# Five tables of 12,500 rows summed on chip for the late samples instead of gathered, and look-ups of 512 samples

## Chip, core and metric

One core of a Trainium2 chip. The metric is the time of one execution on the device in microseconds (us). Engines: PE is TensorE, DVE VectorE, ACT ScalarE, POOL GpSimd, SP the engine that issues most transfers.

## What is computed

A recommendation model's tower for 2048 samples with 39 fields. Each field's id picks a row of 64 numbers from its table; only the row's sum is used. There are 3 tables of 125,000 rows, 7 of 12,500 and 29 of 1000 or 1250.

```python
e = stack([tbl_f[ids[:, f]] for f in range(39)], axis=1)   # 2048 x 39 x 64
s = sum(e, axis=-1)                                        # 2048 x 39
z = s[:, ROW] * s[:, COL]                                  # 741 pairs
h = concatenate([z, dense_ctx], axis=1)                    # 2048 x 757
h = maximum(h @ W_top1 + b_top1, 0)                        # 512
h = maximum(h @ W_top2 + b_top2, 0)                        # 256
y = h @ W_top3                                             # 2048 x 1
```

## The kernel before

The samples lie as 128 partitions x 16 slots (T), sample = 16 x partition + slot. A step g works on two slots (256 samples), so there are 8.

**Gathers.** The 10 big tables (NG) are gathered by POOL, one indirect DMA for each slot and field: 20 a step, 160 in all, into `rows`, which holds two steps. The gathers of step g wait until `row_sums` has summed the rows of step g-2 on VectorE (L403).

**Look-ups.** The 29 small tables come as nine groups (NQ) of 3, 4 or 2 tables, one "piece" of 1 MB each (128 partitions x 32 rows of 64), through six slots of SBUF. VectorE sums them (`sum_half`, L362, 16 rows a time), but ScalarE those of groups 4 and 7, row by row (L634). `place`, `table_high`, `table_low` lay the sums out as a 128x128 table, split into a high and a low f32r part. An id is split into a first digit (id >> 5) and a second (id & 31). A look-up of one group for 256 samples (a "turn"): TensorE forms 1 - (digit - row)^2 for both digits (`select_inputs`, L751, two products), ScalarE's relu makes one-hots of it (L597), TensorE multiplies the table by the first digit's one-hot (`select`, L758, high and low), VectorE multiplies by the second digit's one-hot (`keep`, L391), and TensorE adds up each table's 32 rows with a matrix of ones (`collect`, L780, f32). 36 turns, for the samples of steps 0 to 3 (AHEAD = 4), run ahead of the steps; then steps 0 to 3 each look up nine groups for step g+4 (`look`, `keep_parts`, L397). The order in the turns is written out: `ON_VECTOR`, `ON_SCALAR`, `ROW_TURNS`, `W1_TURNS` say at which turn VectorE or ScalarE does what else.

**Steps.** Step g, for g = 0 to 6: TensorE computes the first layer of step g (72 products of 128x256, as high x high, high x low, low x high; `first_layer`, L839; the first 9 of them are done ahead, in `head`), transposes z of step g+1 (L815), the second layer (24 products), the last layer. ScalarE makes high parts (L643, L655) and VectorE low parts (L441, L456), and between them the row sums and pair products of step g+1 (`row_sums`, `double`, `pairs`, L433). Step 6 holds step 7 too, by rows and sample by sample (L829, L872). Every engine works through its instructions in order.

Of the kernel before, what the change touches and what calls it, by code (L numbers as in the profile page):

```python
# [31 lines left out]
P = 128  # L32
B = 2048
T = B // P
# [18 lines left out]
AHEAD = 4  # L53
# [16 lines left out]

def plan():

    gathered = sorted((f for f in range(NF) if VOCAB[f] > 1250), key=lambda f: VOCAB[f])
# [16 lines left out]
NQ = len(GROUPS)  # L90
ORDER = GATHERED + [f for group in GROUPS for f, _ in group]
F = NF - NG
KF = 4 * F + 1
BASE = [sum(len(g) for g in GROUPS[:q]) for q in range(NQ)]
LANES = P // AHEAD
ONE_AT = P - 1
assert F <= LANES and BASE[-1] + 4 <= LANES


def build(nc, ids, dense, tables, small_rows, coef, const, w1, w2, b2, w3, rows_of_2, out):  # L100
    f32 = mybir.dt.float32
    f32r = mybir.dt.float32r
    i32 = mybir.dt.int32
    ALU = mybir.AluOpType
# [3 lines left out]
    with ExitStack() as ctx:  # L108
# [9 lines left out]

        ids_sb = sb("ids_sb", [P, T, NF], i32)
        rows = sb("rows", [P, 2, TT, NG * D])  # L120
        digits = sb("digits", [P, T, 2 * F], i32)
        feat = sb("feat", [P, T, KF])
        featT = sb("featT", [P, T * P], f32r)
        coef_raw = sb("coef_raw", [P, NQ * 2 * P], mybir.dt.int16)
        coef_sb = sb("coef_sb", [P, NQ, 2, P], f32r)
        const_sb = sb("const_sb", [P, const.shape[1]])
        blocks = const_sb[:, 0:4 * NQ].rearrange("p (q j) -> p q j", j=4)
        windows = sb("windows", [P, 2 * P + 4])
        windows_r = sb("windows_r", [P, 2 * P + 4], f32r)
# [22 lines left out]
        h1_rows = sb("h1_rows", [P, TT, N1])  # L152
        h2_rows = sb("h2_rows", [P, 2, N2])
# [963 lines left out]
```

## Time and profile before

| | us |
|---|---|
| median of 3 runs (228.76 to 230.27) | 229.94 |
| profiled execution | 230.02 |
| its span on the chip | 228.2 |
| PE busy | 190.1 (83%) |
| POOL busy | 158.8 (70%) |
| DVE busy | 123.4 (54%) |
| ACT busy | 100.8 (44%) |

The span is from the first to the last instruction of the profiled execution. A busy PE counts overlapping matmuls, whose ends are modelled: the time that one costs in a stream is read from the distance of two starts.

### The profile page before, as it was taken

Reading aid. Unit: us, or ns where it says so; the run is one execution under the profiler, and the core shown is the slowest. Engines: PE = TensorE matmul, PEld = TensorE weight load, DVE = VectorE, ACT = ScalarE, POOL = GpSimd, SP = SyncE. Lnnn points to the kernel's source line nnn. Section 1 sums busy time; section 2 is a strip of 40 time slices with the busy share of each in tenths; the row PEclk is TensorE's granted clock in tenths of the full one; section 3 lists DMA queues with packets and bytes.
Section 4 is the critical chain, followed back from the end, with each engine's and each line's share of the span. In section 5 each row is a group of like instructions: output and inputs, shape, how many; then the busy total and the mean of one; then the engine's idle time right before and its main releaser. Section 6 shows DMA issues by size and latency. Waiting matters only on the chain.

```text
span 228.2 us, 3787 instructions
## 1 busy us (share of the span) xinstructions
PE 190.1 (83%) x1352; PEld 171.9 (75%) x1352; DVE 123.4 (54%) x221; ACT 100.8 (44%) x307; POOL 158.8 (70%) x169
## 2 busy tenths in 40 slices
PE   0659989999889999999999649999897029996993
PEld 0547556777689999999999649999897029995782
DVE  2289939998878745682764045742702053053315
ACT  2355999998443554553364212641412004221330
POOL 5777777777878777777777777777777777774000
PEclk9999999999999999999999967999999557999799
DMA  5999999161111111111111111111111111111000
GB/s 132 279 355 395 397 372 337 37 167 27 23 23 26 27 25 32 23 31 23 27 25 23 29 23 23 29 24 30 26 29 23 29 23 26 29 23 23 3 0 1
DMA packets 9170, 18.25 MB, mean 80 GB/s; under 512 B 3546, under 2 KB 4303, under 8 KB 8004
## 3 DMA queue, kind: packets, MB, share of 16 engines
q1 hardware_dynamic: 4036, 12.82, 16.5%
q0 software_dynamic: 5120, 5.25, 11.2%
q8 instruction: 8, 0.13, 0.2%
q14 instruction: 6, 0.05, 0.1%
HBM read 18.05 MB, written 0.01 MB: 79 GB/s over the span
## 4 chain that ended last, share of the span: by engine, by line
POOL 60%; issue 20%; PE 15%; DVE 2%; DMA 2%; ACT 0%
POOL rows L316 60%; PE h_ps L839 6%; PE h_ps L872 4%; DMA rows<-in_tbl,ids_sb 1%; PE zt_ps L815 1%; DMA ids_sb<-in_ids 1%; DVE z L433 1%; PE zt_ps L872 1%; PE sel_ps L839 1%; PE zt_ps L829 1%; PE sel_ps L872 1%; PE h_ps L969 0%; PE s_ps L889 0%; DVE s L403 0%; DVE h_lo L462 0%
## 5 line engine op out<-in xcount | busy, mean ns | idle before, releaser
L316 POOL DMA_INDIRECT rows<-in_tbl,ids_sb x160 | 157.7, 986 | 49.5 <-issue 48.5
L839 PE MATMUL h_ps<-zt_hi,w_hi 128*128 128x256 f32 x168 | 48.2, 287 | 1.1 <-DVE zt_lo L441 1.1
L839 PE MATMUL h_ps<-zt_lo,w_hi 128*128 128x256 f32 x168 | 47.7, 284 | 0.0
L839 PE MATMUL h_ps<-zt_hi,w_lo 128*128 128x256 f32 x168 | 47.6, 283 | 0.0
L597 ACT ACTIVATE onehot<-a_ps 128x512 fp32r<-128x512 f32 x54 | 32.4, 600 | 33.0 <-PE a_ps L751 27.8
L397 DVE TENSOR_TENSOR kept_parts<-onehot,sel_ps 128x512 fp32r<-128x512 f32 x36 | 24.8, 688 | 19.4 <-PE sel_ps L765 18.6
L839 PEld LDWEIGHTS h_ps<-zt_hi,w_hi 128*128 128x128 f32 x168 | 32.4, 193 | 1.7 <-DVE zt_lo L441 1.3
L839 PEld LDWEIGHTS h_ps<-zt_lo,w_hi 128*128 128x128 f32 x168 | 32.4, 193 | 0.0
L839 PEld LDWEIGHTS h_ps<-zt_hi,w_lo 128*128 128x128 f32 x168 | 32.3, 192 | 0.0
L403 DVE TENSOR_REDUCE s<-rows 128x640 f32 (+3 forms) x17 | 13.0, 775 | 35.6 <-DMA rows<-in_tbl,ids_sb 35.6
L751 PE MATMUL a_ps<-featT,coef_sb 117*128 (+1 forms) x108 | 25.7, 321 | 2.1 <-ACT onehot L597 1.1
L643 ACT ACTIVATE zt_hi<-zt_ps 128x512 fp32r<-128x512 f32 x20 | 11.7, 596 | 26.4 <-PE zt_ps L815 26.2
L815 PE MATMUL zt_ps<-ident,z 128*128 128x128 f32 x80 | 11.9, 289 | 13.5 <-DVE z L433 12.5
L751 PEld LDWEIGHTS a_ps<-featT,coef_sb 117*128 117x128 f32 x108 | 17.9, 200 | 6.2 <-ACT onehot L597 4.6
L815 PEld LDWEIGHTS zt_ps<-ident,z 128*128 128x128 f32 x80 | 9.8, 149 | 14.3 <-DVE z L433 12.9
L655 ACT ACTIVATE h_hi<-h_ps 128x512 fp32r<-128x512 f32 x14 | 8.4, 598 | 26.3 <-PE h_ps L839 26.3
L362 DVE TENSOR_REDUCE sums<-piece 128x16 f32<-128x1024 f32 x14 | 16.9, 1213 | 5.2 <-DMA piece<-in_small 5.2
L441 DVE TENSOR_TENSOR zt_lo<-zt_ps,zt_hi 128x512 fp32r<-128x512 f32 x20 | 13.6, 688 | 8.5 <-ACT zt_hi L643 8.5
L456 DVE SCALAR_TENSOR_TENSOR h_lo<-h_ps,h_hi 128x512 fp32r<-128x512 f32 x14 | 9.6, 686 | 13.2 <-ACT h_hi L655 13.2
L780 PE MATMUL s_ps<-kept,windows 128*128 128x256 f32 x54 | 16.3, 387 | 0.0
L634 ACT ACTIVATE piece<-piece 128x64 f32<-128x64 f32 x64 | 16.0, 271 | 0.0
L839 PE MATMUL h_ps<-h_hi,w_hi 128*128 128x256 f32 x52 | 15.9, 305 | 0.0
(117 smaller groups left out, 370.0 us busy)
## 6 DMA issues: line engine op xcount, KB each, us to landing
piece<-in_small SPq DMA_DIRECT2D x9, 1024.0 KB, 15.1
rows<-in_tbl,ids_sb POOLq DMA_INDIRECT x160, 2.4
piece<-in_w SPq DMA_DIRECT2D x2, 768.0 KB, 6.4
piece<-in_w SPq DMA_DIRECT2D x1, 512.0 KB, 3.8
coef_raw<-in_coef SPq DMA_DIRECT2D x1, 409.5 KB
ids_sb<-in_ids SPq DMA_DIRECT2D x1, 273.0 KB, 3.1
b_w_rows<-in_rows_of SPq DMA_DIRECT2D x1, 256.0 KB
dense_sb<-in_dense_ctx SPq DMA_DIRECT2D x1, 128.0 KB, 8.2
```

Source lines behind the costliest of these rows:

```text
L316: nc.gpsimd.indirect_dma_start(out=rows[:, slot, t, f * D:(f + 1) * D], out_offset=None, in_=tables[f], in_offset=bass.IndirectOffsetOnAxi ...
L362: nc.vector.tensor_reduce(sums[:, q, now], piece[:, n % PIECE_SLOTS, :].rearrange("p (r d) -> p r d", d=D)[:, now, :], axis=AX.X, op=ALU.a ...
L397: nc.vector.tensor_tensor(kept_parts[:, slot, :, :], onehot[:, slot, 1:2, :].bitcast(f32).broadcast_to((P, 2, NB)), sel_ps[:, :].rearrange ...
L403: nc.vector.tensor_reduce(s[:, bass.ds(g * TT + t, 1), first:last], rows[:, slot, t, first * D:last * D].rearrange("p (o f d) -> p o f d", ...
L441: nc.vector.tensor_tensor(zt_lo[:, part], zt_banks[banks, c][:, :], zt_hi[:, part].bitcast(f32), ALU.subtract).then_inc(zt_lo_made, 1)
L597: nc.scalar.activation(onehot[:, slot, :, :].rearrange("p a b -> p (a b)"), bank_[:, :], ACT.Relu).then_inc(onehot_made, 1)
L634: nc.scalar.activation(there, there, ACT.Copy, accum_out=sums[:, q, row:row + 1]).then_inc(row_summed, 1)
L751: last = nc.tensor.matmul(bank_[:, side * NB:(side + 1) * NB], coef_sb[0:KF, q, side, :], featT[0:KF, bass.ds(g * NB, NB)], start=True, st ...
L780: last = nc.tensor.matmul(to, window(q, windows, lane, lanes), kept[:, n % SEL_RING, :], start=(n == numbers[0]), stop=(n == numbers[-1]))
L815: last = nc.tensor.transpose(zt_banks[banks, c][:, (k * TT + t) * P:(k * TT + t + 1) * P], z[:, parity, t, (2 * c + k) * P:(2 * c + k + 1) ...
L839: last = nc.tensor.matmul(out_ap, lhs[a][:, k, m * P:(m + 1) * P], rhs[b][:, k * NB:(k + 1) * NB], start=(k == 0 and (a, b) == terms[0]), ...
L872: last = nc.tensor.matmul(out_ap, lhs[a][:, k * NB + t * P:k * NB + (t + 1) * P], rhs[b][:, k, :], start=(k == 0 and (a, b) == terms[0]), ...
```

## The change

- The gathered tables are ordered by size, and for step pairs 4-5 and 6-7 the last 3 and 5 of those with 12,500 rows aren't gathered: 20, 20, 20, 20, 14, 14, 10, 10 gathers a step. Those five tables are streamed whole instead (3.2 MB each, 20 "strips" through the piece slots), their row sums taken in steps 0 to 3 on VectorE (15 strips of 24 or 25 x 64) and ScalarE (5 x 24 rows), and looked up like a small group with first digit id & 127 (128 rows) and second digit id >> 7 (98 rows).
- A look-up covers 512 samples. Before the steps 27 turns look up 1536 samples; steps 0 to 4 do 4, 5, 3, 3 and 2.
- Only the first digit's one-hot is made by TensorE and ScalarE. The second digit is computed as a byte, written to DRAM, and read back repeated over 32 (or 98) partitions; `keep` compares it with the row's number and multiplies in one instruction.
- `collect` writes 32 partitions of one bank: each of the up to four look-ups uses its own group of 32 columns. `turn_back` folds the groups with a matrix.
- The coefficients are 69 rows instead of 117 and lie in the buffer of step 1's gathered rows, whose gathers wait for them. The steps are unrolled.

```diff
-AHEAD = 4
+AHEAD = 3
+STREAMED = (0, 0, 3, 5)
+STRIPS = ((0, 25), (25, 50), (50, 74), (74, STREAM_ROWS))
+STEP_UNITS = {0: [(u, 3) for u in range(0, 4)], 1: [(u, 3) for u in range(4, 9)],
+              2: [(NQ + i, 2) for i in range(STREAMED[2])],
+              3: [(NQ + i, 3) for i in range(3)], 4: [(NQ + i, 3) for i in range(3, STREAMED[3])]}
+VECTOR_STRIPS = {0: [(0, 0), (0, 1), (0, 2), (1, 0)], 1: [(1, 1), (1, 2), (2, 0), (2, 1), (2, 2)],
+                 2: [(3, 0), (3, 1), (3, 2)], 3: [(4, 0), (4, 1), (4, 2)]}
+SCALAR_STRIPS = {0: [0], 1: [1, 2], 2: [3], 3: [4]}
...
+            sp.wait_ge(low_digits_made, 1)
+            sp.dma_start(low_dram.rearrange("f (c b) -> (f c) b", b=QB), low_digits).then_inc(
+                low_written, 16)
+            load_piece(2)
+            sp.wait_ge(low_written, 16)
+            for q in range(NQ):
+                count = len(GROUPS[q])
+                sp.dma_start(low_spread[0:SMALL_LOW * count, q, :],
+                             low_dram[BASE[q]:BASE[q] + count, :].unsqueeze(1).broadcast_to(
+                                 (count, SMALL_LOW, T * P))).then_inc(low_in[q], 16)
+                if q == 0:
+                    load_piece(3)
+                if q == 2:
+                    load_piece(4)
+                if q == 4:
+                    load_piece(5)
...
+            for n in range(PIECE_SLOTS, NQ):
+                load_piece(n)
...
             def gather(g, slot, last_step=False):
+                count = gathered_columns(g)
                 for t in range(TT):
-                    for f in range(NG):
+                    for f in range(count):
...
-            gather(1, 1)
+            pool.wait_ge(coef_made, 2)
+            gather(1, 1)
...
+            def keep(n, bank_):
...
+                nc.vector.scalar_tensor_tensor(out=kept[0:count, n % KEPT_RING, :], in0=spread,
+                                               scalar=const_sb[0:count, own:own + 1], in1=bank_[0:count, :],
+                                               op0=ALU.is_equal, op1=ALU.mult).then_inc(kept_made, 1)
...
+                kept_of(0, 1)
+                strips_of(0, 1)
+                kept_of(1, 2)
+                strips_of(1, 2)
+                h1_low(g, 0)
+                row_sums(g + 1, 0)
+                kept_of(2, 3)
+                row_sums(g + 1, 1)
+                double(g + 1)
+                pairs(g + 1, nxt, 0)
+                pairs(g + 1, nxt, 1)
+                kept_of(3, 4)
+                strips_of(2, 3)
+                h1_low(g, 1)
+                kept_of(4, 5)
+                for c in range(3):
+                    zt_low(g + 1, nxt, c)
+                strips_of(3, len(mine))
+                if g in TABLES_IN_STEP:
+                    for i in TABLES_IN_STEP[g]:
+                        split_stream(i)
...
+                nc.tensor.matmul(bank_[:, :], coef_sb[0:KF, u, :], featT[0:KF, h * QB:(h + 1) * QB],
+                                 start=True, stop=True).then_inc(a_done, 1)
...
+                nc.tensor.matmul(looked_ps[group * LANES:(group + 1) * LANES, :],
+                                 const_sb[0:count, start:start + LANES], kept[0:count, n % KEPT_RING, :],
+                                 start=first, stop=last).then_inc(collected, 1)
```

SP's queue at the start of the program. Before, from the second transfer of ids (`piece` is a group of small tables, the last row W_top1):

```order
L271 DMA ids_sb<-in_ids 128x546
L272 DMA const_sb<-in_const 128x40
L285 DMA coef_raw<-in_coef 117x512
L292 DMA piece<-in_small 128x2048
L288 DMA coef_raw<-in_coef 117x1792
L292 DMA piece<-in_small 128x2048 x8
L298 DMA piece<-in_w 128x3x512 x2
```

Now, from the transfer of the low digits to DRAM to that of the last three pieces:

```order
L405 DMA low_dram<-kept 116x512
L392 DMA piece<-in_small 128x2048
L411 DMA low_spread<-low_dram 96x1x2048
L392 DMA piece<-in_small 128x2048
L411 DMA low_spread<-low_dram 96x1x2048 x2
L392 DMA piece<-in_small 128x2048
L411 DMA low_spread<-low_dram 96x1x2048 x2
L392 DMA piece<-in_small 128x2048
L411 DMA low_spread<-low_dram 128x1x2048 x3
L411 DMA low_spread<-low_dram 64x1x2048
L421 DMA high_dram<-high_digits 20x512
L392 DMA piece<-in_small 128x2048 x3
```

The nine pieces stood together; now the nine spreads stand among them, and all nine ahead of the last three pieces.

VectorE in a step, from the second row sum of the next step to the copy ahead of its pair products. Before (a step of the loop; ISA and REGISTER_ALU rows set registers):

```order
L403 TENSOR_REDUCE s<-rows 128x10
L396 ISA
L397 TENSOR_TENSOR kept_parts<-onehot,sel_ps 128x512
L396 REGISTER_ALU
L397 TENSOR_TENSOR kept_parts<-onehot,sel_ps 128x512
L454 ISA
L456 SCALAR_TENSOR_TENSOR h_lo<-h_ps,h_hi 128x512
L423 ISA
L425 ISA
L425 COPY s<-s 128x2x19
```

Now, in step 0, from its first keep to both pair products (x2):

```order
L586 SCALAR_TENSOR_TENSOR kept<-low_spread,const_sb,sel_ps 96x512
L557 TENSOR_REDUCE strip_sums<-piece 128x25
L586 SCALAR_TENSOR_TENSOR kept<-low_spread,const_sb,sel_ps 96x512
L557 TENSOR_REDUCE strip_sums<-piece 128x25
L646 SCALAR_TENSOR_TENSOR h_lo<-h_ps,h_hi 128x512
L592 TENSOR_REDUCE s<-rows 128x10
L586 SCALAR_TENSOR_TENSOR kept<-low_spread,const_sb,sel_ps 96x512
L592 TENSOR_REDUCE s<-rows 128x10
L615 COPY s<-s 128x2x19
L623 TENSOR_TENSOR z<-s 128x741 x2
```

Two sums of strips now stand ahead of `h_lo`, the row sums and the pair products.

## Rows read from the trace of the kernel before

**Rows 1.** The page's chain that ended last, by engine.
```profile
POOL 60%; issue 20%; PE 15%; DVE 2%; DMA 2%; ACT 0%
```

**Rows 2.** Timeline of three engines: start us, us, instruction [idle before, releaser].
```profile
10.73 2.35 DVE L362 TENSOR_REDUCE sums<-piece 128x16 f32<-128x1024 f32 x2 [4.52 <-DMA piece<-in_small]
13.18 0.29 DVE L373 TENSOR_TENSOR table<-sums,const_sb 128x128 f32<-128x128 f32 x1
...
15.84 1.22 DVE L362 TENSOR_REDUCE sums<-piece 128x16 f32<-128x1024 f32 x1 [0.64 <-DMA piece<-in_small]
...
55.60 0.42 DVE L391 TENSOR_TENSOR kept<-onehot,sel_ps 128x256 f32<-128x256 f32 x1 [0.16 <-PE sel_ps L758]
...
63.74 0.39 PE L839 MATMUL h_ps<-zt_hi,w_hi 128*128 128x256 f32 x1 [1.11 <-DVE zt_lo L441]
...
208.07 0.95 POOL L316 DMA_INDIRECT rows<-in_tbl,ids_sb  x1 [0.30 <-issue]
...
209.35 0.75 DVE L403 TENSOR_REDUCE s<-rows 128x9 f32<-128x576 f32 x1 [3.24 <-DMA rows<-in_tbl,ids_sb]
```

**Rows 3.** Waits: engine and line, whom it waited for: us, times, longest.
```profile
DVE s L403 <- DMA rows<-in_tbl,ids_sb: 35.6, 7, 11.0
```

**Rows 4.** Stretches: us, busy PE, PEld, DVE, ACT, POOL (instructions), clock, DMA share, GB/s.
```profile
20.00:30.00 10.00, 9.33 (x51) 6.68 (x50) 8.78 (x19) 9.14 (x56) 7.56 (x9) 1.00 1.02 396
80.00:90.00 10.00, 10.00 (x88) 9.98 (x86) 4.49 (x8) 4.75 (x13) 7.56 (x9) 1.00 0.14 28
180.00:190.00 10.00, 2.87 (x14) 2.87 (x15) 4.30 (x7) 1.20 (x2) 7.56 (x9) 0.50 0.12 23
```

**Rows 5.** Timeline of ScalarE: the copies of y that end steps 3 and 4.
```profile
153.42 0.17 ACT L704 ACTIVATE y<-h_ps 128x2 f32 x1 [0.43 <-PE h_ps L969]
...
167.93 0.17 ACT L704 ACTIVATE y<-h_ps 128x2 f32<-128x2 f32 x1 [1.14 <-PE h_ps L969]
```

**Rows 6.** The chain that ended last, in order of time: start us, us, what.
```profile
194.44 0.96 PE h_ps L969 x8
195.40 8.23 PE h_ps L839 x69
...
204.34 0.44 PE zt_ps L829 x4
...
209.22 2.31 issue
211.53 0.96 PE zt_ps L829 x4
...
212.92 4.66 PE h_ps L872 x15
...
218.01 2.10 PE h_ps L872 x9
```

**Rows 7.** The page's DMA queues: packets, MB, share of 16 engines.
```profile
q1 hardware_dynamic: 4036, 12.82, 16.5%
q0 software_dynamic: 5120, 5.25, 11.2%
```

**Rows 8.** Groups of VectorE instructions by line: count | busy, mean ns | idle before.
```profile
L397 DVE TENSOR_TENSOR kept_parts<-onehot,sel_ps 128x512 fp32r<-128x512 f32 x36 | 24.8, 688 | 19.4 <-PE sel_ps L765 18.6
...
L362 DVE TENSOR_REDUCE sums<-piece 128x16 f32<-128x1024 f32 x14 | 16.9, 1213 | 5.2 <-DMA piece<-in_small 5.2
...
L433 DVE TENSOR_TENSOR z<-s 128x741 f32 (+3 forms) x18 | 14.7, 842 | 0.2
```

**Rows 9.** Timeline of ScalarE in its row sums, one table row each.
```profile
22.26 0.24 ACT L634 ACTIVATE piece<-piece 128x64 f32<-128x64 f32 x1
...
22.50 0.24 ACT L634 ACTIVATE piece<-piece 128x64 f32<-128x64 f32 x1
```

**Rows 10.** Timeline of TensorE: the two passes of a collect, then the next product.
```profile
42.08 0.59 PE L780 MATMUL s_ps<-kept,windows 128*128 128x256 f32 x2
42.32 0.59 PE L751 MATMUL a_ps<-featT,coef_sb 117*128 117x256 f32 x2
```

More of the change, by code:

```diff
@@ L90, with streamed_column, gathered_columns, unit_lane @@
 NQ = len(GROUPS)
+NU = NQ + X
 ORDER = GATHERED + [f for group in GROUPS for f, _ in group]
 F = NF - NG
-KF = 4 * F + 1
+LOOK = NG - X
+NL = NF - LOOK
+KF = 2 * NL + 1
 BASE = [sum(len(g) for g in GROUPS[:q]) for q in range(NQ)]
[L95 to L100, printed above, removed]
+ONE_AT = LANES - 1
+assert all(VOCAB[f] == 12500 for f in GATHERED[LOOK:])
+assert F <= LANES
+def streamed_column(i):
+    return NG - 1 - i
+def gathered_columns(g):
+    return NG - STREAMED[g * TT // QT]
+def unit_lane(u):
+    return BASE[u] if u < NQ else streamed_column(u - NQ) - LOOK
+def unit_rows(u):
+    return SMALL_LOW * len(GROUPS[u]) if u < NQ else STREAM_ROWS
+STEP_UNITS = {0: [(u, 3) for u in range(0, 4)], 1: [(u, 3) for u in range(4, 9)],
[4 more added lines that the diff above has]
+SCALAR_STRIPS = {0: [0], 1: [1, 2], 2: [3], 3: [4]}
+TABLES_IN_STEP = {0: [0], 1: [1, 2], 2: [3], 3: [4]}
+def build(nc, ids, ids_T, dense, tables, small_rows, stream_rows, coef, const, w1, w2, b2, w3, rows_of_2, out):
     f32 = mybir.dt.float32
@@ L672, in step @@
                 h1_high(g, 1)
+                hots(4, 5)
                 if late:
                     zt_high_of(0)
[L675 to L685 removed]
+                else:
+                    for c in range(3):
+                        zt_high(g + 1, nxt, c)
@@ new lines, in select, with collect @@
+            def select(n, bank_):
+                u, _ = units[n]
+                count = unit_rows(u)
+                for half in range(2):
+                    part = table[:, u, half, 0:count] if u < NQ else stream_table[:, u - NQ, half, :]
+                    last = nc.tensor.matmul(bank_[0:count, :], part, onehot[:, n % HOT_RING, :],
+                                            start=(half == 0), stop=(half == 1))
+                last.then_inc(sel_done, 1)
+            def collect(n, group, first, last):
+                u, _ = units[n]
+                start = ((SMALL_WINDOW if u < NQ else STREAM_WINDOW) + ONE_AT - unit_lane(u))
+                count = unit_rows(u)
+                nc.tensor.matmul(looked_ps[group * LANES:(group + 1) * LANES, :],
+                                 const_sb[0:count, start:start + LANES], kept[0:count, n % KEPT_RING, :],
+                                 start=first, stop=last).then_inc(collected, 1)
@@ L922, in step @@
                     first_layer(n // 2, n % 2)
-                    if n > 1:
-                        look(n - 2)
-                late = not looking and g + 2 == STEPS
-                apart = late
-                if more and not late:
+                    if n in (1, 3, 5):
+                        look((n - 1) // 2)
+                if not late:
                     pe.wait_ge(z_made, TT * (g + 2))
@@ L931, in step @@
                     transpose_z(g + 1, nxt, 1, nxt)
-                look(6)
+                look(3)
                 pe.wait_ge(w2_split, 1)
```

763 lines of the change are left out of this document (413 added, 350 removed).

## Prediction

> **What bounds the kernel now.** I read the chain of work that ended last first. It is the gathers: 60% of the span on POOL and 20% of issue time, nearly all between those same gathers [rows 1]. One gather takes 0.95 us with 0.30 of issue ahead of it, and the last of the 160 ends at 209.0 us [rows 2]: one per 1.29 us in the mean. The waits by engine say who suffers: VectorE waits 35.6 us in seven waits for gathered rows [rows 3]. Next the stretches of 10 us: TensorE is busy 10.00 of 10 in the steps with look-ups, but 2.87 in 180 to 190, where it has run out of features, and its granted clock is 0.50 there, the lower of its two levels (1.2 GHz, not 2.4) [rows 4]. A step without look-ups takes 14.5 us, by ScalarE's y copy that ends each step: 153.42 to 167.93 [rows 5]. The last stretch, from step 6, is 195.40 to the end at 228.2 [rows 6].
>
> **The change part by part. Gathers.** 4 steps of 20, 2 of 14, 2 of 10: 128 instead of 160, 32 x 1.27 = 41 us less. POOL would end near 168 if nothing held it, so the gathers stop being the bound by themselves, and the time has to be rebuilt from the other engines. I build it in four pieces: look-ups until the last small table is placed, the rest until step 0, the seven steps, the tail.
>
> **Piece 1, the transfers.** Nine tables of 1 MB arrive through one queue. At 20 to 30 us it moves 396 GB/s at a DMA share of 1.02 [rows 4], of which some 25 are gathers' (their 5.25 MB over the span, [rows 7]): 371/16 = 23.2 KB per us and DMA engine, 2.8 us for a table's 65.5 KB on each of 16. The new spreads of low digits are nine transfers of 64 to 128 rows of 2 KB. How many engines carry one? The queue's row counts 4036 packets [rows 7]. The 22 transfers have 3690 contiguous runs (tables 9 x 128 = 1152, W_top1 768, W_top2 512, small weights 384, ids 256, coefficients 2 x 117 = 234, constants, dense and output 128 each), which leaves 346 short ones at their ends. One for each of 16 engines would be 352; the six missing are explained if each of the two coefficient transfers, of 117 rows, ran on 13 engines, the largest divisor of 117 up to 16. By the same reading a spread, whose source is counted 3, 4 or 2 rows (each repeated 32 times) and whose target is 96, 128 or 64 rows, runs on 3, 4 or 2 engines, and always puts 32 runs of 2 KB = 65.5 KB on the lowest one: 2.8 us there, as much as a whole table, instead of 0.5 to 0.7. The Trainium skill's page "DMA: Bandwidth & Descriptors" states the same in its section "Rules for kernel authors": an outermost dimension smaller than 16 confines the transfer to that many engines. By that rule, the trace's missing six packets agree; a spread over all 16 engines would give the first rival's time.
>
> The queue is served in order: tables 0 and 1 are used from 10.73 and 15.84 us, each as soon as it lands [rows 2]. A table has landed only when its slowest share has. In SP's order all nine spreads stand ahead of tables 6, 7 and 8 (counted from 0 as issued). On the lowest engine the id rows (29 x 2 KB) and the coefficients (69 rows, 3 engines: 23 x 3.6 KB) add some 105 KB ahead of it, up to 4.5 us: between 15.8 and 20.3 I take 17.5. Then come the small digit transfers (0.7), tables 2 to 5, nine spreads and table 6: 14 x 2.8 = 39.2. Table 6 lands at **57.4 us**.
>
> VectorE needs it at turn 12. Until there it does 12 keeps, 6 half sums, 4 splits with placings. A half sum is 1.21 us [rows 8], or 1.15 where two stand together (2.35, [rows 2]); a keep of 512 columns with a u8 input isn't in the trace: between the 0.42 of 256 columns [rows 2] and the 0.69 of kept_parts with 512 [rows 8] I take 0.60. A split with placing is two pieces of 32 columns and one of 256: between one placing of 128 columns, 0.29 [rows 2], and three, 0.87, I take 0.8. That is 7.2 + 6.9 + 3.2, and 2 more where ScalarE's row sums (0.24 each, [rows 9], 4 to 5 a turn) lead: 19.5. Started at about 19 to 25 us (low digits go to DRAM and back behind table 2), it is done by 39 to 45. So VectorE, and TensorE behind it, stand still for about 13 to 18 us until 57.4.
>
> From there to the last keep: 15 keeps 9.0, 6 half sums 6.9, 4 splits 3.2, two row sums 1.5, four W_top1 halves 2.5: 23.1, end **80.5**.
>
> **Piece 2.** Before, the last keep ahead of the pair products ended at 56.0 and step 0 began at 63.74 [rows 2], with two keeps (0.74) in it: 7.0. Step 0 begins at **87.5** (before: 63.7). What it buys: 1536 samples looked up, not 1024.
>
> **Piece 3, the steps.** One 128x256 product starts every 0.118 to 0.12 us (69 in 8.23), a 512-column one every 0.233 (9 in 2.10) [rows 6]. A step without look-ups has 96 products 11.3, 12 transposes 1.3, 8 last-layer products 1.0 [rows 6]: 13.6, measured 14.5 [rows 5]. A look-up costs TensorE three products of 512, 0.70, plus its collect: f32, two passes, 0.24 for 256 columns [rows 10], so 0.47 alone, and nothing if hidden behind one in another column group; the trace has no two groups at once, I take 0.25 each. The Trainium skill's page "TensorE: Matmul & The Clock Gate", Part 3, gives a speed-up of 2.38 for three column tiles of 512; by that an estimate of 0.20 each would make the sum 0.9 us less. No row here shows it. Turning back 0.5. So TensorE alone needs 17.9, 18.9, 17.0, 17.0, 16.1 us in steps 0 to 4 (4, 5, 3, 3, 2 look-ups).
>
> But VectorE and ScalarE now also sum 16 MB of strips in the same steps, in a fixed order. A strip of 25 rows on VectorE is 1600 elements, 1.21 x 1600/1024 less the fixed part = 1.8 us; 24 rows on ScalarE 5.8 us. Walking through step 0: two keeps and two strips come before h_lo, two row sums (0.75 for 9 fields at 209.35, so 0.8 for 10, [rows 2]) and the pair products (two of 0.84 and up, [rows 8]): these end at 11.9 us of the step, TensorE is at 9.5 and waits **2.4**. The third strip stands before the second h_lo, which ends at 16.5 while TensorE is at 14.0: **2.5**. Step 0: 17.9 + 4.9 = 22.8. Step 1 has five strips on VectorE and 48 rows on ScalarE, a quarter of them ahead of its second one-hot and the last 6 of step 0 ahead of its first: TensorE waits 0.9 and 0.7 for one-hots, 2.5 for pairs, 2.5 for h_lo and zt_lo: 25.5. Step 2: 12 rows of ScalarE left over delay the first one-hot by 2.3; 17.0 + 5.9 = 22.9. Step 3: 17.0 + 4.6 = 21.6. Step 4, no strips: 16.1 + 1.9 = 18.0. Step 5: 14.5. Sum **125.3**. The waits are my walk through each engine's order with these durations; no row of before shows them. Strip transfers (0.8 MB, 2.1 us each at the rate above, 20 in 110 us) lie under this.
>
> **Piece 4.** From step 6 to the end took 32.8 (195.40 to 228.2), of which 2.3 was a wait for the last rows and 1.7 the lower clock behind it (15 products in 4.66 where 15 x 0.233 = 3.5, four transposes in 0.96 where 0.44 is usual) [rows 6]: **28.8** where the rows are in time. They are: POOL's third step of gathers waits for row sums at turn 21 (near 75 us instead of 45), so from 76 us 88 gathers end near 190 to 205, and step 6 needs its last rows near 222.
>
> Sum: 87.5 + 125.3 + 28.8 = 241.6 us of span against 228.2. The profiled execution's time is 230.0, 1.8 over its span, and stands at the runs' median (229.94). So **243.4 us**, 6% slower. I count over 1% as measurable here.
>
> **Rivals.** (1) The other side: spreads on all 16 engines. Place: the queue ahead of table 6; price 39.2 - 20 = 19 us; it decides if table 6 lands before about 43. Then turn 12 never waits, piece 1 ends at 19.3 + 42.6 = 61.9, step 0 begins at 68.9, and the end is 68.9 + 125.3 + 28.8 = 223.0, **224.8 us**, 2.3% faster. For it: tables themselves use all engines. Against: the missing six packets. Chance 0.22. (2) The queue is narrow, but half of the 23 us of waits inside steps 0 to 4 isn't there (shorter strips, one-hots ready earlier): 243.4 - 12 = **231.4**, about the same. For it: in the old steps these waits are near zero (TensorE 10.00 of 10). Against: VectorE's order. 0.10. (3) Narrow, and worse: collects don't overlap (17 x 0.22 = 3.7 more), the clock is at its lower level where TensorE starts again after the hole (as after 180 us), strips land late: **252**. 0.08. (4) Gathers remain the bound: only if POOL waits for row sums until 76 us and the steps take under 105 us together; POOL's end near 205 plus the 19 us from the last row sum to the end (209.35 to 228.2, [rows 2]) gives 224 at the earliest, so it decides nothing in the likeliest case; held within (1) and (2).
>
> **How the numbers follow.** My forecast has 0.60; its own range is 236 to 252 (table 6 at 54 to 62, collects at 0 to 0.47, waits of 18 to 27). Range with the rivals: 224 to 254; left out are the lower half of (1) and the upper end of (3), under 0.2. Faster by over 1% (below 227.6): nearly all of (1), 0.21. Within 1%: half of (2) and edges, 0.09. Slower: 0.70.
>
> **What would show it.** Table 6's half sum waits on its transfer from about 42 until 57 (right), or starts at once (rival 1). Step 0's first product at 87; DMA share well below 1 from 25 to 60 us while VectorE waits. Step 1 at 25 us with waits of TensorE on z, h_lo and one-hot. Wrong it would be most simply if the hole isn't there, or if steps 0 to 3 take under 20 us each.

## The result, and the profile after

Forecast 243.4 us; measured **266.49 us** (265.67 to 267.55) against 229.35 (228.31 to 230.27) for the kernel before: ratio 1.162, 95% interval 1.155 to 1.170. The sign was right, the size was not: the time lies above the range (224 to 254). The profiled execution has a span of 264.8 us. By the forecast's own pieces:

| | forecast, us | after, us | missed by |
|---|---|---|---|
| table 6 lands | 57.4 | 65.05 | 7.7 |
| last keep ends, then step 0 starts | 80.5, 87.5 | 91.5, 99.0 | 11.5 in all |
| steps 0 to 5 | 22.8, 25.5, 22.9, 21.6, 18.0, 14.5 = 125.3 | 26.6, 29.6, 25.4, 22.9, 18.9, 13.8 = 137.2 | 11.9 |
| tail | 28.8 | 28.6 | -0.2 |
| span | 241.6 | 264.8 | 23.2 |

A step is taken from one of ScalarE's y copies to the next (the first from TensorE's first product at 99.00). The page's chain that ended last, which answers [rows 1], and its queues, which answer [rows 7]:

```profile
PE 46%; DVE 19%; DMA 13%; SPq 11%; ACT 6%; issue 4%; DVEq 0%
...
q1 hardware_dynamic: 8345, 31.42, 36.7%
q0 software_dynamic: 4096, 4.20, 7.5%
```

POOL has left the chain: the bound by gathers is gone, as forecast. In its place stand TensorE, VectorE and, before step 0, transfers and SyncE's queue (SPq). VectorE's timeline, answering [rows 2], shows the hole:

```profile
48.21 0.74 DVE L586 SCALAR_TENSOR_TENSOR kept<-low_spread,const_sb,h_ps 96x512 f32<-96x512 uint8 x1 [0.78 <-PE h_ps L945]
65.07 1.22 DVE L523 TENSOR_REDUCE sums<-piece 128x16 f32<-128x1024 f32 x1 [16.12 <-DMA piece<-in_small]
```

The keep of turn 11 starts at 48.21, and then nothing until table 6's first half sum at 65.07, 16.12 us of waiting. SyncE's issues in that time (start, us, instruction):

```profile
23.09 6.99 SPq L411 DMA_DIRECT2D low_spread<-low_dram  x2
30.12 4.68 SPq L392 DMA_DIRECT2D piece<-in_small  x1
34.84 12.19 SPq L411 DMA_DIRECT2D low_spread<-low_dram  x4
47.07 1.17 SPq L421 DMA_DIRECT2D high_dram<-high_digits  x1
48.28 3.74 SPq L392 DMA_DIRECT2D piece<-in_small  x3
```

An issue that takes SyncE 0.36 us in an empty queue takes 3 to 4.7 us here. Tables 6 to 8 are issued only at 48.28, and table 6 lands 16.8 us later. The trace holds each DMA engine's completion of a transfer: of a spread of three tables there are three at the end and a lone early one, of four tables four, of two tables two. Thirteen engines had brought their share of table 6 by 56.9 us, the other three at 61.7, 63.7 and 65.0. So the spreads do run on as many engines as they have tables, as the forecast derived. The Trainium skill's page "DMA: Bandwidth & Descriptors", section "Rules for kernel authors", says that an outermost dimension below 16 confines a transfer to at most that many engines, and these completions agree.

Stretches (us, busy PE, PEld, DVE, ACT, POOL, clock, DMA share, GB/s), answering [rows 4]:

```profile
40.00:50.00 10.00, 6.80 (x23) 2.77 (x21) 6.87 (x13) 4.42 (x28) 7.56 (x9) 0.83 0.42 111
110.00:120.00 10.00, 6.62 (x36) 5.91 (x40) 6.22 (x9) 1.79 (x3) 7.87 (x8) 0.75 0.35 95
180.00:190.00 10.00, 9.14 (x68) 8.46 (x68) 6.28 (x8) 8.06 (x54) 5.69 (x6) 1.00 0.12 23
```

At 40 to 50 us the sixteen engines are busy 0.42 in the mean, although SyncE can't get a transfer in. In step 0 (110 to 120) the clock is 0.75 in the mean, and no engine is busy for 7 of 10 us but POOL. TensorE's timeline there:

```profile
111.42 1.77 PE L989 MATMUL zt_ps<-ident,z 128*128 128x128 f32 x8 [2.68 <-DVE z L623]
112.84 1.20 PE L945 MATMUL sel_ps<-onehot,table 128*96 128x512 f32 x2
...
117.24 0.39 PE L1013 MATMUL h_ps<-h_hi,w_hi 128*128 128x256 f32 x1 [1.97 <-DVE h_lo L646]
...
119.89 1.94 PE L954 MATMUL looked_ps<-kept,const_sb 96*32 96x512 f32 x8
...
122.63 0.28 PE L1013 MATMUL h_ps<-zt_hi,w_hi 128*128 128x256 f32 x1
```

Both waits that the forecast gave step 0 are there (2.4 and 2.5 forecast, 2.68 and 1.97 measured). What it left out stands behind them: eight transposes take 1.77 us instead of 1.09 (their time in a kernel below that doesn't fall), two select products 1.20 instead of 0.70, the collects 1.94 instead of 1.07. The granted clock is at its lower level (1.2 GHz) from 111.7 to 115.1, right behind the first wait, and again from 118.5 to 121.9, behind the second.

### The profile page after: what moved, and what is told of

The parts are those of the page before. It is cut to its first block, busy times and chain, and to the rows that moved or that the text cites. A ratio compares the mean times of both kernels' runs of the same rounds, so it can differ in the third digit from the quotient of the medians.

```text
span 264.8 us, 3487 instructions
## 1 busy us (share of the span) xinstructions
PE 198.0 (75%) x1176; PEld 153.7 (58%) x1176; DVE 144.0 (54%) x222; ACT 114.3 (43%) x515; POOL 126.6 (48%) x136
## 4 chain that ended last, share of the span: by engine, by line
PE 46%; DVE 19%; DMA 13%; SPq 11%; ACT 6%; issue 4%; DVEq 0%
PE h_ps L1013 20%; SPq L411 8%; DMA piece<-in_small 6%; PE looked_ps L954 5%; DMA low_dram<-kept 5%; PE zt_ps L989 5%; DVE kept L586 4%; DVE strip_sums L557 4%; ACT piece L818 4%; DVE z L623 3%; PE h_ps L1046 3%; PE sel_ps L945 3%; DVE s L592 3%; DMA kept<-in_ids_T 2%; SPq L392 2%
## 5 line engine op out<-in xcount | busy, mean ns | idle before, releaser
L465 POOL DMA_INDIRECT rows<-in_tbl,ids_sb x128 | 125.8, 982 | 97.3 <-DVE s L592 57.7
L1013 PEld LDWEIGHTS h_ps<-zt_hi,w_hi 128*128 128x128 f32 x168 | 32.3, 192 | 3.2 <-issue 2.3
L945 PE MATMUL sel_ps<-onehot,table 128*96 128x512 f32 (+2 forms) x36 | 15.3, 514 | 25.0 <-DVE table L546 24.7
L1013 PEld LDWEIGHTS h_ps<-zt_lo,w_hi 128*128 128x128 f32 x168 | 32.3, 192 | 0.8
L818 ACT ACTIVATE piece<-piece 128x64 f32<-128x64 f32 x120 | 28.8, 248 | 1.9 <-DMA piece<-in_stream 1.9
L557 DVE TENSOR_REDUCE strip_sums<-piece 128x25 f32<-128x1600 f32 (+1 forms) x15 | 26.7, 1788 | 0.0
L775 ACT ACTIVATE onehot<-a_ps 128x512 fp32r<-128x512 f32 x31 | 18.2, 588 | 19.5 <-PE a_ps L936 19.5
L523 DVE TENSOR_REDUCE sums<-piece 128x16 f32<-128x1024 f32 x14 | 16.9, 1209 | 17.6 <-DMA piece<-in_small 17.6
L936 PE MATMUL a_ps<-featT,coef_sb 69*128 69x512 f32 x31 | 16.4, 529 | 11.7 <-ACT onehot L775 8.7
L945 PEld LDWEIGHTS sel_ps<-onehot,table 128*96 128x96 f32 (+2 forms) x36 | 7.1, 217 | 29.0 <-DVE kept L586 20.9
L989 PE MATMUL zt_ps<-ident,z 128*128 128x128 f32 x80 | 14.1, 326 | 12.6 <-DVE z L623 10.7
L818 ACT ACTIVATION_READ_ACCUMULATOR piece<-piece 128x1 f32 x120 | 23.2, 194 | 0.0
L954 PE MATMUL looked_ps<-kept,const_sb 96*32 96x512 f32 (+3 forms) x88 | 22.6, 784 | 0.0
L840 ACT ACTIVATE h_hi<-h_ps 128x512 fp32r<-128x512 f32 x14 | 8.3, 596 | 28.6 <-PE h_ps L1013 28.6
L586 DVE SCALAR_TENSOR_TENSOR kept<-low_spread,const_sb,sel_ps 96x512 f32<-96x512 uint8 (+2 forms) x18 | 13.3, 740 | 13.5 <-PE sel_ps L945 10.3
L989 PEld LDWEIGHTS zt_ps<-ident,z 128*128 128x128 f32 x80 | 11.0, 166 | 14.6 <-DVE z L623 11.9
```

What stands on the lines that cost most here:

```text
L465: nc.gpsimd.indirect_dma_start(out=rows[:, slot, t, f * D:(f + 1) * D], out_offset=None, in_=tables[f], in_offset=bass.IndirectOffsetOnAxi ...
L523: nc.vector.tensor_reduce(sums[:, q, now], piece[:, n % PIECE_SLOTS, :].rearrange("p (r d) -> p r d", d=D)[:, now, :], axis=AX.X, op=ALU.a ...
L557: nc.vector.tensor_reduce(strip_sums[:, i, first:last], piece[:, slot, 0:(last - first) * D].rearrange("p (r d) -> p r d", d=D), axis=AX.X ...
L586: nc.vector.scalar_tensor_tensor(out=kept[0:count, n % KEPT_RING, :], in0=spread, scalar=const_sb[0:count, own:own + 1], in1=bank_[0:count ...
L775: nc.scalar.activation(onehot[:, n % HOT_RING, :], bank_[:, :], ACT.Relu).then_inc(onehot_made, 1)
L818: nc.scalar.activation(there, there, ACT.Copy, accum_out=strip_sums[:, i, first + row:first + row + 1]).then_inc(strip_row_summed, 1)
```

## The experiments

The expectations call a kernel by the label that stands in brackets in its heading. Where no range is given, the time is that of one run; four runs of the changed kernel lie within 0.7% of each other, four of e9 within 1.7%, so a difference of 1 or 2 us between two experiments shows nothing. Edits are given in short form.

### Wide spreads (e1)

```
-for q: sp.dma_start(low_spread[0:32 * count, q, :], low_dram[BASE[q]:BASE[q] + count].unsqueeze(1).broadcast_to((count, 32, T * P)))
+for q, j: sp.dma_start(low_spread[32 * j:32 * (j + 1), q, :], low_dram[BASE[q] + j:BASE[q] + j + 1].broadcast_to((32, T * P)))
```

> The same bytes, but each of the 29 tables' low digits goes out in a transfer of its own with 32 target rows and a source counted 32 (29 transfers instead of 9). Theory A (a transfer runs on as many DMA engines as its outermost count divides into, and 3 or 4 engines at 65.5 KB each make the hole): each spread then takes 0.2 us per table on 16 engines, table 6 lands near 42 instead of 65, VectorE's wait of 16.1 us for it is gone, step 0 begins near 80 to 83 instead of 99, and the end is 16 to 20 us earlier: 245 to 249. Rival B (the hole comes from the number of transfers or from SyncE, which takes 2.9 us in the median to issue a spread): 29 issues at 2.9 us are 84 us, so the small tables come later still and the time is 290 or more. Rival C (the hole moves into the wait for the strips): 260 to 265.

Measured 243.76 us, 22.7 less than the change. VectorE's timeline, SyncE's, and a stretch:

```profile
43.94 1.22 DVE L524 TENSOR_REDUCE sums<-piece 128x16 f32<-128x1024 f32 x1 [0.19 <-DMA piece<-in_small]
...
27.52 6.46 SPq L412 DMA_DIRECT2D low_spread<-low_dram  x14
...
40.00:50.00 10.00, 7.86 (x31) 3.66 (x30) 8.23 (x15) 7.99 (x48) 7.56 (x9) 0.84 1.02 381
```

Table 6 lands at 43.9 on all sixteen engines within 1.5 us, the wait is 0.19, fourteen issues take 6.46 us together where four took 12.19, the DMA share is 1.02 instead of 0.42, and step 0 starts at 79.4 instead of 99.0. Theory A holds, B is refuted. Of the 22.7 us, 19.6 are gained ahead of step 0, and the rest in steps 0 and 1, which are shorter than after (25.4 and 27.5 for 26.6 and 29.6). It also tests the forecast's rival 1, which had priced this case at 224.8 us, faster than before: even with the hole gone the change is slower. Its look-ups take from 19.7 to 71.9 us, not 19.3 to 61.9, with VectorE busy 44.9 of these 52.2 us and waiting most of the rest for select products. Its steps (25.4, 27.5, 25.4, 22.9, 18.9, 13.9) are 134.0 together, not 125.3.

### No strip sums (e2)

```
-tensor_reduce(strip_sums[:, i, first:last], piece[:, slot, 0:(last - first) * D] ...)
+tensor_reduce(strip_sums[:, i, first:first + 1], piece[:, slot, 0:D] ...)
-SCALAR_ROWS = STRIPS[SCALAR_STRIP][1] - STRIPS[SCALAR_STRIP][0]
+SCALAR_ROWS = 4
```

> Leaves out nearly all of the strip sums: VectorE sums one row of a strip instead of 24 or 25, ScalarE 4 of 24; the strips are still transferred. The looked-up values of the five streamed tables are then not the reference's. Theory A (steps 0 to 3 are long because TensorE waits for pair products, h_lo and one-hots that stand behind strip sums, and drops to the lower clock after these waits): steps 0 to 3, now 26.6, 29.6, 25.4 and 22.9 us, become 18.5 to 20 each, and the time falls by 25 to 30, to 235 to 240. Rival B (the steps are long because of the collects and select products on TensorE itself, 0.9 us a collect, and strips lie beside them): they fall by less than 3 us each, time 255 to 262.

Measured 244.41 us. Steps 21.3, 23.4, 19.6, 19.3, 17.8, 13.9: 115.3 instead of 137.2, so the sums of the strips cost 22 us, all of it in steps. In each stretch of 10 us from 80 to 240 the clock is 1.00. TensorE in step 0:

```profile
110.02 1.09 PE L993 MATMUL zt_ps<-ident,z 128*128 128x128 f32 x8 [1.58 <-DVE z L624]
110.87 0.70 PE L949 MATMUL sel_ps<-onehot,table 128*96 128x512 f32 x2
...
115.29 1.07 PE L958 MATMUL looked_ps<-kept,const_sb 96*32 96x512 f32 x8
```

Four collects (two passes each) take 1.07 us, and the next product starts 0.99 behind their start. In the changed kernel three take 1.06 and a single one 1.05, with 0.99 and 0.98 to the next start:

```profile
83.67 1.06 PE L954 MATMUL looked_ps<-kept,const_sb 128*32 128x512 f32 x6
...
85.57 1.05 PE L954 MATMUL looked_ps<-kept,const_sb 128*32 128x512 f32 x2
```

Collects in different column groups thus run side by side. The forecast's 0.25 each is right for four, although a collect alone costs 0.98 and not the 0.47 it had inferred from [rows 10]. So it is wrong for any other number: the five of step 1 cost 1.97 here.

Theory A has the cause right and the size too large (steps 0 and 1 stay above 20 us, and the time above 240), and rival B falls. TensorE's busy time in the six steps, in the changed kernel and then here, splits the 22 us:

```profile
sum 137.22, PE 117.03 PEld 104.13 DVE 79.51 ACT 64.66 POOL 75.50; mean PE 19.50 PEld 17.35 DVE 13.25 ACT 10.78 POOL 12.58
```

```profile
sum 115.28, PE 106.83 PEld 95.96 DVE 56.11 ACT 41.26 POOL 75.36; mean PE 17.80 PEld 15.99 DVE 9.35 ACT 6.88 POOL 12.56
```

The products are the same. The waits of TensorE fall from 20.2 to 8.5 us, and its busy time by 10.2, since it now works at the upper clock throughout. But without strip sums the six steps still take 14 us more than TensorE's own work as I had summed it (101.4): 8.5 of waits, and 5.4 because that sum was too small. Of these 5.4, the collects make 1.7 (5.9 us for 4.25) and turning back 1.7 (4.25 for 2.5).

### Pair products first (e3, and e10 with VectorE's order alone)

```
 kept_of(0, 1)
-strips_of(0, 1)
+row_sums(g + 1, 0)
 kept_of(1, 2)
-strips_of(1, 2)
+row_sums(g + 1, 1)
 h1_low(g, 0)
-row_sums(g + 1, 0); kept_of(2, 3); row_sums(g + 1, 1); double(g + 1); pairs(g + 1, nxt, 0); pairs(g + 1, nxt, 1)
-kept_of(3, 4); strips_of(2, 3); h1_low(g, 1); kept_of(4, 5)
+double(g + 1); pairs(g + 1, nxt, 0); kept_of(2, 3); pairs(g + 1, nxt, 1); strips_of(0, 2)
+kept_of(3, 4); h1_low(g, 1); strips_of(2, 3); kept_of(4, 5)
...
ScalarE:
-copy of y; strips_of(3, 4)
+zt_high 0, 1; strips_of(3, 4); zt_high 2
```

> Order alone: in a step VectorE does row sums and pair products before its strip sums, ScalarE does its last quarter of strip rows before the third zt_hi instead of behind y. Theory A (it is the order, VectorE and ScalarE have room): TensorE's waits of 2.7 and 2.5 us for z and their lower clock behind them go, 3 to 4 us in each of steps 0 to 3, and VectorE's four waits of 5.5 us before it splits a streamed table go: 250 to 254. Rival B (VectorE's work in steps 0 and 1, 17 and 20 us, is the bound whatever the order): the waits move to h_lo and kept, time 260 to 265.

Measured 267.22 us: no gain, and my favoured theory missed. Step 0 fell from 26.6 to 24.6 and step 4 to 17.4, but step 1 rose from 29.6 to 32.3 and step 3 from 22.9 to 24.3. To find whose order did it, VectorE's alone was changed:

> The changed kernel with e3's order on VectorE alone (row sums and pair products ahead of the strip sums), ScalarE's order unchanged. e3 had step 0 at 24.6 instead of 26.6, but step 1 at 32.3 instead of 29.6. Theory A (step 1 was lengthened by ScalarE, whose last quarter of strip rows stood ahead of the third zt_hi while its strip had not come): step 1 comes back under 29, the time is 258 to 262. Rival B (it was VectorE: strips summed later free their slots later, and everything behind comes late): step 1 stays above 31 and the time at 264 to 268.

Measured 273.58 us, step 1 at 35.7: theory A is refuted, B holds, and it costs more than B had said. The row of ScalarE, and then VectorE's, in this second kernel:

```profile
139.66 0.26 ACT L817 ACTIVATE piece<-piece 128x64 f32<-128x64 f32 x1 [7.30 <-DMA piece<-in_stream]
...
143.14 0.69 DVE L646 SCALAR_TENSOR_TENSOR h_lo<-h_ps,h_hi 128x512 fp32r<-128x512 f32 x1 [5.50 <-ACT h_hi L839]
```

ScalarE stands for 7.30 us on a strip. SyncE may load that strip, and those ahead of it in the queue, only when VectorE has summed the ones six places earlier, which now come behind the pair products; and ScalarE's h_hi stands behind its strip rows, so VectorE and TensorE wait too (TensorE 7.48 us for a one-hot; in e3 7.92). So the engines' orders hang together with the order of the transfers.

### Both edits (e4)

> The two edits before together (wide spreads; pair products first). Theory A (a hole in the start-up and waits in the steps are independent terms): the gains add, 16 to 20 and 10 to 14: 231 to 239. Rival B (gathers become the bound again once TensorE is earlier: POOL needs 128 x 1.27 = 163 us plus its waits): 238 to 245, with VectorE waiting for gathered rows in the steps.

Measured 244.31 us. Theory A missed: the gains don't add, since the second is none (with wide spreads 243.76 without it and 244.31 with it). The time lies in rival B's range, but VectorE waits for no gathered row here, so it isn't B either. Step 0 starts at 78.2, steps 24.0, 31.8, 24.7, 24.2, 17.4, 13.8.

### Filler for the clock (e5)

```
+for _ in range(18): nc.tensor.matmul(looked_ps[:, 0:NB], w1_hi[:, 0, 0:P], zt_hi[:, 0:NB], start=True, stop=True)
 pe.wait_ge(z_made, TT * (g + 2))
...
+for _ in range(12): nc.tensor.matmul(looked_ps[:, 0:NB], w1_hi[:, 0, 0:P], w1_hi[:, 1, 0:NB], start=True, stop=True)
 pe.wait_ge(h1_lo_made, 2 * (g + 1))
```

> The changed kernel with throwaway products on TensorE: in steps 0 to 3, 18 of 128x256 ahead of its wait for pair products (2.1 us at the upper level) and 12 ahead of its wait for the second h_lo (1.4 us). Results unchanged. Theory A (after a wait of 2 to 3 us TensorE works at the lower clock, and that is most of what steps 0 to 3 took beyond the forecast: in step 0 the 30 instructions behind the waits took 3.3 us more than the same at the upper level): the granted clock stays at 1.00 in these steps, and steps 0 to 3 become 2 to 3 us shorter each although TensorE has 3.5 us more to do: 254 to 259. Rival B (the clock is not what counts; VectorE's order sets the steps): the filler lies in the waits and the time stays at 263 to 267. Rival C (the filler is in the way): above 270.

Measured 266.37 us, the same as without. The stretch behind the first wait, in the changed kernel and then with filler (same columns as above):

```profile
111.40:117.20 5.80, 3.85 (x16) 3.36 (x16) 3.02 (x4) 1.20 (x2) 4.34 (x5) 0.71 0.14 28
```

```profile
111.40:117.20 5.80, 4.75 (x39) 4.43 (x38) 4.20 (x5) 1.25 (x3) 4.38 (x5) 1.00 0.32 67
```

In step 0 the clock stays at the upper level and the step takes 24.0 instead of 26.6, although TensorE does 30 products more. Those 30 take 3.5 us, of which 3.0 lie in what were waits, so the lower clock had cost about 3.1 us in this step; the two kernels compared under "No strip sums" give 3.2. Step 1 falls from 29.6 to 28.2, with a new stretch at the lower level from 125.1 to 128.5, behind a wait of 0.86 for a one-hot that ends at 124.6. Steps 2 to 4 become 1.4 us longer each. In step 4, which has no filler, it is the clock (the whole step, in the changed kernel and then here):

```profile
203.50:222.40 18.90, 17.62 (x135) 15.78 (x135) 8.29 (x14) 7.29 (x25) 8.83 (x9) 1.00 0.09 17
```

```profile
201.73:222.08 20.35, 19.06 (x135) 17.00 (x135) 8.30 (x14) 7.29 (x26) 8.93 (x10) 0.92 0.08 15
```

The clock is at the lower level from 203.6 to 207.0, around a wait of 0.86 for a one-hot that is there in both kernels. So filler in two waits of a step doesn't hold the clock through its other waits, and theory A's "2 to 3 us shorter each" is true of step 0 alone; the time is in rival B's range.

### An earlier start (e6: e1 with these edits too)

```
-low_ids: 116 rows; coef_raw[0:69]
+low_ids: 128 rows; coef_raw[0:80]
-second_digits_of_streamed() ahead of sum_half(0, half)
+if n == 2: second_digits_of_streamed() behind keep(n)
```

> Wide spreads as in e1, and all start-up loads on 16 engines: the low ids padded from 116 to 128 rows, the coefficients from 69 to 80; and VectorE makes the streamed tables' second digits behind turn 2, not ahead of its first half sum. Theory A (in e1 the look-ups are bound by VectorE from its first half sum at 19.7 us, and that waited 10.2 us for the high ids, which stood behind loads on 3 and 4 engines): the first half sum starts near 11 to 12, the first keep near 17 instead of 24, step 0 near 71 to 73 instead of 79.4: 235 to 238, against 243.8. Rival B (the way of the low digits to DRAM and back holds the first keep at 22 or later): 240 to 243. Rival C (table transfers then bound the turns): VectorE waits for tables 2 to 8, 239 to 244.

Measured 244.1 us, 0.3 more than wide spreads alone. The first keep starts at 16.92 instead of 24.33, and then:

```profile
41.86 1.22 DVE L524 TENSOR_REDUCE sums<-piece 128x16 f32<-128x1024 f32 x1 [6.19 <-DMA piece<-in_small]
```

VectorE reaches turn 12 before table 6 is there. Step 0 starts at 75.8, 3.6 us earlier, and steps 0 and 1 (27.1 and 29.6) give it back. Theory A had the first keep right and step 0 and the gain wrong; C's wait is there, for table 6 above all, and the time is C's.

### Three streamed tables (e7), or five for the last quarter of the samples (e8), both on e6

```
-STREAMED = (0, 0, 3, 5)
+STREAMED = (0, 0, 3, 3)
```

> e6 with three streamed tables for samples 1024 on instead of three and five: 136 gathers, 9 strips on VectorE and 72 rows on ScalarE, no strips in steps 2 and 3, no look-ups in step 4. Theory A (strip sums lengthen the steps, 22 us for all five tables by e2): steps 2 and 3 lose 3 us each, step 4 3 to 4: 9 to 10 less than e6, 226 to 229, near the kernel before. Rival B (136 gathers, 173 us of POOL plus its stall, are the bound again): VectorE waits for the last gathered rows and it stays within 4 us of e6.

Measured **225.66 us**. Steps 25.5, 28.4, 23.5, 19.3, 14.1, 14.3; step 0 starts at 70.0. Theory A holds for the steps, which are 12.7 us shorter than in e6. The other 5.7 us come ahead of step 0, where table 6 lands at 36.1 instead of 41.9; why it does, the runs leave open.

```
-STREAMED = (0, 0, 3, 5)
+STREAMED = (0, 0, 0, 5)
```

> e6 with all five streamed tables used for the last 512 samples only: 140 gathers, the five look-ups in step 4, and the strip sums spread over steps 0 to 3 (3, 4, 4, 4 on VectorE; 24, 24, 24, 48 rows on ScalarE). Theory A (steps 0 and 1 are long because four and five strips and 72 rows stand in them): steps 0 to 3 become 24, 25, 21 and 22, step 4 20.5: 8 to 12 less than e6, 225 to 229. Rival B (gathers bound: 140 x 1.27 = 178 us plus POOL's stall): the last gather near 195, step 6 begins by 214, no more than 3 us lost. Rival C (total strip work counts, not its place): within 4 us of e6.

Measured 238.28 us. Steps 25.6, 30.4, 21.8, 19.1, 26.0, 13.8: step 1 stays long with four strips on VectorE and 24 rows on ScalarE, and step 4 with five look-ups takes 26.0 where e6 with two took 19.0. Against e6 that is 5.8 us less, 4.6 of them ahead of step 0. Theory A missed. The last gather ends at 193 and step 6 starts at 208, so it isn't rival B. Rival C fits the steps, which are 1.3 us shorter in all than in e6: placing the same strip work elsewhere gained nearly nothing.

### Orders that fit each other, with three (e9), with five (e11), and with narrow spreads (e12)

```
 ScalarE, in a step:
-hot 0; strips 0/4; hot 1; h_hi 0; ...; hot 3; strips 2/4; h_hi 1; ...; y; strips 3/4
+hot 0; hot 1; strips 0/4; h_hi 0; ...; hot 3; h_hi 1; strips 2/4; ...; zt_hi 1; strips 3/4; zt_hi 2; ...; y
-strips = [(i, k) for i in range(X) for k in range(len(STRIPS))]
+strips = [(i, k) for i in range(X) for k in (3, 0, 1, 2)]
-for n in range(PIECE_SLOTS, NQ): load_piece(n)        behind all spreads
+load_piece(6), (7), (8) behind the spreads of q = 3, 5, 6
```

VectorE's order is that of e3; the rest is e7.

> e7 (225.7 us) with four orders changed and no work changed: pair products and row sums ahead of the strip sums on VectorE (as in e3); ScalarE's four quarters of strip rows moved into its idle stretches (behind the second one-hot, the third, the second h_hi, and ahead of the third zt_hi), none behind y; ScalarE's strip of a table transferred ahead of VectorE's three; small tables 6 to 8 issued behind the spreads of groups 3, 5 and 6, not behind all. Theory A (in steps 0 and 1 of e7, 25.5 and 28.4 us, TensorE waits for work that merely stands behind strip sums, and falls to the lower clock behind each wait): these two become 21 to 24 each, the wait for table 6 of 1.6 us is gone: 214 to 219. Rival B (as in e3, the move only shifts the waits to h_lo, kept and late strips): 223 to 228. Rival C (gathers, 136 x 1.27 us, bind by then): not under 214.

Measured **216.46 us** (214.91 to 218.57), ratio to the kernel before 0.949, 95% interval 0.939 to 0.958. Step 0 starts at 71.0; steps 24.7, 25.6, 18.0, 17.7, 13.7, 13.7 = 113.5. The page's chain and POOL's last gather:

```profile
PE 65%; DVE 19%; DMA 6%; issue 6%; ACT 2%; SPq 0%; DVEq 0%
...
180.07 0.94 POOL L458 DMA_INDIRECT rows<-in_tbl,ids_sb  x1 [0.30 <-issue]
```

The four orders together give about 9 us against e7, one run, all of it in the steps (113.5 for 125.2; step 0 starts 1.0 later). VectorE's order, which gained nothing before, is one of them, and ScalarE now waits for no strip; how the 9 us divide among ScalarE's order, VectorE's and the strips' in the queue no run shows. The 136 gathers end at 181, and VectorE waits for no gathered row.

> e9 with the change's own five streamed tables (128 gathers) instead of three (136): everything else as in e9. Theory A (with spreads on 16 engines and the strip sums out of the way, a streamed table beyond the third costs its strip sums and its select products on the engines that bound, and takes gathers off an engine that no longer does): steps 2, 3 and 4, 18.0, 17.7 and 13.7 in e9, become 20, 20 and 17.5, as e3 had 17.4 in step 4: 7 to 10 more than e9, 223 to 227, a little faster than the kernel before. Rival B (fewer gathers still pay): 212 to 217. Rival C (with five tables the strips stall ScalarE again as in e3): 232 to 240.

Measured 232.67 us (230.53 to 233.87), ratio 1.015, interval 1.008 to 1.023: 1.5% slower than the kernel before with everything else mended. Steps 24.2, 28.5, 24.7, 24.2, 17.4, 13.7 = 132.8, 19 more than with three tables, although it starts step 0 at 70.1. Theory A had the kind of the cost and half its size, and its "a little faster than the kernel before" was wrong. The time lies in rival C's range, but not by C's cause: ScalarE waits for no strip. Steps 2 and 3, 18.0 and 17.7 without strips, are 24.7 and 24.2 with them: TensorE waits 3.5 us in each for `h_lo` and `zt_lo`, and its granted clock is 0.86 there instead of 1.00. So the fourth and fifth table cost about 16 us in time, and the eight gathers they save bring nothing, since gathers no longer bound.

> e9 with the nine narrow spreads of the change (3, 4 or 2 engines) and all else as in e9, small tables 6 to 8 between the spreads. Theory A (each narrow spread holds the queue on its lowest engine for 3.2 us, wherever it stands): from 12 us, seven tables and nine spreads take 16 x 3.2 = 51, the last spread lands near 63, where VectorE is at that turn by about 56: step 0 begins 6 to 10 later than in e9 (71.0): 222 to 227. Rival B (the wait is for table 6 behind all spreads alone, and is gone once it is issued earlier): within 3 of e9, 213 to 219. Rival C (as much as in the changed kernel, 16 to 20): 232 to 237.

Measured 233.39 us, 16.9 more than with wide spreads. Step 0 starts at 89.6 instead of 71.0; the steps are the same to 0.1 us. VectorE's waits (us, times, longest) and two stretches:

```profile
DVE kept L578 <- DMA low_spread<-low_dram: 13.6, 5, 5.7
...
20.00:30.00 10.00, 6.28 (x15) 2.54 (x15) 8.43 (x17) 6.20 (x40) 7.56 (x9) 0.50 0.95 281
30.00:40.00 10.00, 9.31 (x23) 4.01 (x26) 5.86 (x11) 7.40 (x47) 7.56 (x9) 0.50 0.50 131
```

Issued earlier, table 6 is waited for less, but VectorE now waits five times for a spread, and TensorE works through these waits at the lower clock. The narrow spreads cost about as much in this order as in the changed kernel's (19.6 us to step 0): rival C, in size.

## Why the prediction was right and wrong

**Gathers.** Right: 128 gathers don't bound. They end at 224.6, not at 190 to 205, since POOL waits 29.8 us for the row sums at turn 21 until 83.95, but nobody waits for the last rows.

**Piece 1.** The mechanism was right (3, 4 or 2 engines; table 6 behind nine spreads; VectorE still at turn 12 for 13 to 18 us, measured 16.1). That the 16.1 fits is partly luck: VectorE reached the turn at 48.9, not at 39 to 45, about as late as the table itself. (The terms of that walk add up to 19.3, not 19.5; nothing hangs on it.) The term that was mis-sized is "2.8 us on the lowest engine, like a table": from 19.6, when the low digits had reached DRAM, to 65.05 fourteen transfers took 45.5, which is 3.25 each. That is 6.3 of the 7.7 us; the late start (19.6 instead of 18.2) is the rest. From the half sum at 65.07 to the last keep's end at 91.5 it took 26.4 instead of 23.1. A keep takes 0.74 us, and the next instruction starts 0.65 after it, not 0.60: 0.8 over 15 of them. The other 2.5 are waits of VectorE for select products, the longest 1.19 at 75.70, which the sum had put at nothing. I had looked for the keep's time between two rows of the kernel before (0.42 and 0.69), and it lay above both.

**Piece 2.** 7.5 instead of 7.0.

**Piece 3.** Sum of steps 137.2, forecast 125.3. The forecast had 101.4 of TensorE's own work and 23.9 of waits; measured are 117.0 and 20.2. The waits were right in place and 3.7 too long in sum. The step that failed is TensorE's own work, 15.6 too small. Of that, 10.2 is the lower clock: each wait was added at its own length, with the work behind it at the upper clock, and with the clock up throughout (e2) the same products take 106.8. The prediction counted this loss in the kernel before (1.7 us in its last stretch) and in rival 3, but put it at nothing in the steps. The other 5.4 stand at the upper clock too: collects in numbers other than four, turning back at 0.8 to 1.0 us instead of 0.5, and 2 us that no row divides further. ScalarE's last quarter of strip rows holds VectorE 21.7 us in four waits at the start of steps 1 to 4, but of these only waits of 0.86 to 2.29 for a one-hot reach TensorE, and they are in the 20.2.

**Piece 4.** Right: 28.6 for 28.8.

**The range.** The start of step 0 missed by 11.5 us and the steps by 11.9, to the same side. The range allowed for the waits and for table 6, not for the clock in the steps. Rival 3 (narrow and worse, 252, 0.08) comes nearest, 14 us too low, and of its three reasons only the clock came: it was at the lower level from 50.2 to 77.5, over the end of the hole and the turns behind it. The collects did overlap, and the one wait for a strip was 1.9 us. Rival 1, which held the chance of a faster kernel, was wrong in its own sum: the wide kernel takes 243.8 and not 224.8, since its look-ups take 52.2 us and not 42.6, and its steps 134.0 and not 125.3. Rival 2 didn't come.

## What to carry to other kernels

Before a broadcast or a padded load goes into a queue that others need, count its outermost dimension on both sides: nine transfers of 3, 4 or 2 rows cost 17 and 23 us here against 29 of 32 rows. A wait of TensorE can cost more than its length: count the work behind it at the lower clock too (10 us beside 20 of waits here). Work moved to an engine with room must stand ahead of nothing that the bounding engine waits for, and the order of its transfers has to be changed with it: VectorE's new order alone cost 7 us, with ScalarE's last quarter moved too it gave nothing, and it is part of the four orders that gave 9. Take gathers away only until they stop being the bound: with 136 of them the kernel took 216 us, with 128 and the two more tables to sum 233.

## What the runs showed of the hardware

- With spreads on 2 to 4 DMA engines SyncE comes to take 3 to 4.7 us for the issue of a spread or a table (once 11.2, for a table in e12), while the mean DMA share is 0.42; with wide spreads it takes 0.3 to 0.6 at a share of 1.02. I read this as SyncE being held while one of the transfer's engines is behind, which no row shows directly. What the rows do show is that a narrow transfer also delays the issue of the transfers behind it.
- One, three and four collects of 512 columns in different column groups take the same 1.05 to 1.07 us, 0.98 to 0.99 to the next start. The forecast had drawn an estimate of 0.20 each for three from the Trainium skill's page "TensorE: Matmul & The Clock Gate", Part 3, which gives a speed-up of 2.38 for three column tiles. Here three take the time of one, a speed-up of 3 and 0.33 each; the measurement decides.
- TensorE's clock fell to the lower level around six of the seven waits of over 1.5 us in the steps of the changed kernel, and not behind the longest (2.75 us, at 171.57). With filler in the waits for z and `h_lo` it stayed up around all of these, but fell around three waits of 0.86 us for a one-hot that had left it up without filler. So the length of a wait alone doesn't tell whether the clock falls.
